# A two-layer graph network on one core: every second block's neighbour sum from gathered rows, and a second ring of 20 rows given back by twos

## The diff under test

Blocks with even numbers (25) keep the counts; their window loads, one-hots and histograms are spread over 32 steps, and their collect over the next 32. For the 24 odd blocks the first pass gathers the source rows from the first table: 35 indirect DMAs of 128 rows a block on POOL into a ring of ten rows, 35 selection matrices on VectorE (seven groups of five, two groups deep), and 35 float32 matmuls on TensorE. The sum with the rows kept in memory moves from POOL and ScalarE to VectorE (`features`), the lags of all work on a block's features grow by 30 steps or more, and the loop gets 32 more steps. The buffers `to_q` and `to_s3` are one deep where they were two deep, and the one-hot buffers hold two windows where they held four. In the second pass the ring has 20 rows where it had 18, and `MM` is 2 where it was 6.

```diff
-RG = 18
+RG = 20
...
-BATCHES = NB * WINS // FOUR
 STEPS = NB * WINS
+COUNTED = -(-NB // 2)
+FETCHED = NB // 2
+PAIR = 2 * WINS
+WINDOWS = COUNTED * WINS
+BATCHES = WINDOWS // TWO
+RG1 = 10
+SG1 = 5
+FIRST = 3 * WINS
...
-MM = 6
+MM = 2
...
-        half_r, half_l = AT[TAKE] * FOUR // 2, TAKE * P * FOUR // 2
-        hot1 = Xf[:, o:o + half_r + half_l]
-        o += half_r + half_l
+        half_r, half_l = AT[TAKE], TAKE * P
+        ring1 = Xf[:, o:o + RG1 * W].rearrange("p (k w) -> p k w", w=W)
+        o += RG1 * W
+        sel1 = Xf[:, o:o + 2 * SG1 * P].rearrange("p (h j e) -> p h j e", h=2, e=P)
+        o += 2 * SG1 * P
...
+            k = n % RG
+            return n // RG + 1 + (len(range(k, C * FETCHED, RG1)) if k < RG1 else 0)
...
-        def sources(w):
-
-            return range(NB * (w - 1) // (WINS - 1), NB * w // (WINS - 1))
+        def sources(s):
+
+            return range(NB * (s - 2) // (PAIR - 2), NB * (s - 1) // (PAIR - 2))
+
+        def fetched(s):
+
+            return range(C * (s - 2) // (PAIR - 2), C * (s - 1) // (PAIR - 2))
+
+        def summed1(n):
+
+            if n % C == C - 1:
+                return s_agg, 2 * (n // C) + 2
+            return s_fetched, (C - 1) * (n // C) + n % C + 1
...
-            for b in range(NB):
-                pool.wait_ge(s_old, 16 * (b + 1))
-                pool.wait_ge(s_out_agg, b + 1)
-                pool.tensor_tensor(old0[:, 0:DW], old0[:, 0:DW], junk[:, 0:DW], ALU.add).then_inc(s_opre, 1)
+            pool.wait_ge(s_edges, 16 * 3 * NB)
+            pool.wait_ge(s_part, NB)
+            for n in range(C * FETCHED):
+                if n >= RG1:
+                    pool.wait_ge(*summed1(n - RG1))
+                at = C * (2 * (n // C) + 1) + n % C
+                pool.indirect_dma_start(ring1[:, n % RG1, :], None, t1_d, bass.IndirectOffsetOnAxis(
+                    ap=srci[:, at:at + 1], axis=0)).then_inc(s_g[n % RG1], 16)
...
             def histogram(t):
 
-                n, j = t // FOUR, t % FOUR
+                n, j = t // TWO, t % TWO
                 bank = (psT, psY)[t % 2][:, 1, :]
                 if j == 0:
                     pe.wait_ge(s_r, n + 1)
                 if t >= 2:
                     pe.wait_ge(s_a, t - 1)
                 for c, (lo, hi) in enumerate(REACH):
-                    ins = nc.tensor.matmul(bank[:, lo * NB:hi * NB], hot_l[n % 2][:, TWO * c + j // TWO, :, j % TWO],
-                                           hot_r[n % 2][:, j // TWO, AT[c]:AT[c + 1], j % TWO], start=(c == 0), stop=(c == TAKE - 1))
+                    ins = nc.tensor.matmul(bank[:, lo * NB:hi * NB], hot_l[n % 2][:, c, :, j],
+                                           hot_r[n % 2][:, AT[c]:AT[c + 1], j], start=(c == 0), stop=(c == TAKE - 1))
                 ins.then_inc(s_h, 1)
 
             def collect(b, w):
 
-                bank = psE[:, b % 2, :]
-                if w == 1:
+                bank, i = psE[:, 0, :], b // 2
+                if w == 2:
                     if b >= 2:
-                        pe.wait_ge(s_out_agg, b - 1)
-                    pe.wait_ge(s_a, WINS * (b + 1))
+                        pe.wait_ge(s_opre, b - 1)
+                    pe.wait_ge(s_a, WINS * (i + 1))
                 for s in sources(w):
                     for part, (at0, wide) in enumerate(((0, DW), (DW + 1, D), (DW + 1 + D, D))):
-                        ins = nc.tensor.matmul(bank[:, 0:wide], adj[:, b % 2, s, :], parts_t[:, s, at0:at0 + wide],
+                        ins = nc.tensor.matmul(bank[:, 0:wide], adj[:, i % 2, s, :], parts_t[:, s, at0:at0 + wide],
                                                start=(s == part == 0), stop=(s == NB - 1 and part == 2))
-                if w == WINS - 1:
+                if w == PAIR - 1:
                     ins.then_inc(s_agg, 1)
+
+            def collect_rows(i, w):
+
+                if w == 2 and i >= 1:
+                    pe.wait_ge(s_opre, 2 * i)
+                for k in fetched(w):
+                    n = C * i + k
+                    if k % SG1 == 0:
+                        pe.wait_ge(s_sel, n // SG1 + 1)
+                    pe.wait_ge(s_g[n % RG1], 16 * (n // RG1 + 1))
+                    ins = nc.tensor.matmul(psE[:, 1, 0:DW], sel1[:, n // SG1 % 2, k % SG1, :], ring1[:, n % RG1, 0:DW],
+                                           start=(k == 0), stop=(k == C - 1))
+                    ins.then_inc(summed1(n)[0], 1)
...
-                for t in range(STEPS + 54):
+                for t in range(STEPS + 54 + PAIR):
                     b, w = t // WINS, t % WINS
-                    if t < STEPS:
-                        histogram(t)
-                    if 1 <= b <= NB and w >= 1:
-                        collect(b - 1, w)
-                    if b + 1 < NB and w == 6:
-                        turn_window(b + 1)
+                    i, k = t // PAIR, t % PAIR
+                    if i < COUNTED and k % 2 == 0:
+                        histogram(t // 2)
+                    if 1 <= i <= COUNTED and k >= 2:
+                        collect(2 * (i - 1), k)
+                    if t >= FIRST and (t - FIRST) // PAIR < FETCHED and (t - FIRST) % PAIR >= 2:
+                        collect_rows((t - FIRST) // PAIR, (t - FIRST) % PAIR)
+                    if b % 2 == 0 and i + 1 < COUNTED and w == 6:
+                        turn_window(i + 1)
                     if b < NB and w in (4, 9, 14):
                         move(b, w // 5)
                     for r in range(1, RANKS):
@@ -1023,15 +1063,15 @@
                                 rank_ones(RB * r + i)
                             if t == CYCLE * (r - 1) + 24 + 8 * i:
                                 rank_tri(RB * r + i)
-                    for m in at(t, 51):
+                    for m in at(t, 83):
                         feed_forward(m)
-                    for m in at(t, 48):
+                    for m in at(t, 80):
                         turn_ffn(m)
-                    for m in at(t, 39):
+                    for m in at(t, 71):
                         messages(m)
-                    for m in at(t, 36):
+                    for m in at(t, 68):
                         turn_features(m)
...
             def edge_hots(n):
 
-                b, j = n // FOUR, n % FOUR
+                b, j, first = n * TWO // WINS, n * TWO % WINS // FOUR, n * TWO % FOUR
                 if n >= 2:
-                    dve.wait_ge(s_h, FOUR * (n - 1))
+                    dve.wait_ge(s_h, TWO * (n - 1))
                 for c, (lo, hi) in enumerate(REACH):
                     many = (hi - lo) * NB
-                    v.tensor_tensor(hot_r[n % 2][:, :, AT[c]:AT[c + 1], :],
-                                    keyed_hi[:, b % 2, j, c, :].rearrange("p (g t) -> p g t", t=TWO).unsqueeze(2).broadcast_to(
-                                        [P, TWO, many, TWO]),
-                                    ramp[:, lo * NB:hi * NB, :].unsqueeze(1).broadcast_to([P, TWO, many, TWO]), ALU.is_equal)
+                    v.tensor_tensor(hot_r[n % 2][:, AT[c]:AT[c + 1], :],
+                                    keyed_hi[:, b % 2, j, c, first:first + TWO].unsqueeze(1).broadcast_to([P, many, TWO]),
+                                    ramp[:, lo * NB:hi * NB, :], ALU.is_equal)
                 v.tensor_tensor(hot_l[n % 2][:, :, :, :],
-                                keyed_lo[:, b % 2, j, :, :].rearrange("p c (g t) -> p (c g) t", t=TWO).unsqueeze(2).broadcast_to(
-                                    [P, TAKE * TWO, P, TWO]),
-                                ramp[:, 0:P, :].unsqueeze(1).broadcast_to([P, TAKE * TWO, P, TWO]),
-                                ALU.is_equal).then_inc(s_r, 1)
+                                keyed_lo[:, b % 2, j, :, first:first + TWO].unsqueeze(2).broadcast_to([P, TAKE, P, TWO]),
+                                ramp[:, 0:P, :].unsqueeze(1).broadcast_to([P, TAKE, P, TWO]), ALU.is_equal).then_inc(s_r, 1)
+
+            def pick_rows(n):
+
+                i, g = n // (C // SG1), n % (C // SG1)
+                if n >= 2:
+                    dve.wait_ge(*summed1(SG1 * (n - 1) - 1))
+                k = C * (2 * i + 1) + SG1 * g
+                for j in range(SG1):
+                    ins = v.tensor_scalar(sel1[:, n % 2, j, :], iof[:, :], dstf[:, k + j:k + j + 1], None, ALU.is_equal)
+                ins.then_inc(s_sel, 1)
+
+            def picked_at(n):
+
+                i, k = n // (C // SG1), SG1 * (n % (C // SG1))
+                return FIRST + PAIR * i + min(s for s in range(2, PAIR) if k in fetched(s)) - 3
...
-                if n >= 2:
-                    dve.wait_ge(s_sm, n - 1)
+                    dve.wait_ge(s_sm, n)
...
+                groups = {picked_at(n): n for n in range(FETCHED * C // SG1)}
+                for t in range(STEPS + 58 + PAIR):
                     b, w = t // WINS, t % WINS
+                    for m in at(t, 64):
+                        features(m)
+                    if t in groups:
```

(137 more changed lines are left out.)

31 lines of the change are left out of this document (12 added, 19 removed).

## What the kernel has to compute

```python
def _L0_gnn_ref(feat, W1, W2, b, src, dst):
    out_deg = jnp.maximum(jax.ops.segment_sum(ones, src, num_segments=n), 1.0)
    t1 = feat @ W1
    msg = t1[src] + feat[src] * feat[dst] @ W2
    msg = msg / (jnp.sqrt(out_deg[src]) * jnp.sqrt(out_deg[dst]))[:, None]
    agg = jax.ops.segment_sum(msg, dst, num_segments=n)
    embed = jnp.where(in_cnt[:, None] > 0, t1 + agg, 0) + b
    embed = jax.nn.leaky_relu(embed, negative_slope=0.01)
    return embed / jnp.maximum(jnp.linalg.norm(embed, axis=1, keepdims=True), 1e-12)

# _L1_gnn_ref: m = clifford_linear(h[src] * relation_emb[edge_type]) * gate * norm, summed by dst, then a linear layer
x = x + _L0_gnn_ref(_layernorm(x), L0_gnn_W1, L0_gnn_W2, L0_gnn_b, src, dst)
x = x + _L0_ffn_ref(_layernorm(x)[None], L0_ffn_weight, L0_ffn_bias)[0]
x = x + _L1_gnn_ref(_layernorm(x), edge_index, edge_type_500, ...)
x = x + _L1_ffn_ref(_layernorm(x)[None], ...)[0]
```

## Baseline

| | |
|---|---|
| time, median of 3 runs | 4038.91 us (4032.65 to 4038.93) |
| the profiled execution | time 4033.75 us, span 4032.0 us |
| busy over the span | PE 3611.4 us (90%), DVE 2919.9 us (72%), ACT 1128.0 us (28%), POOL 1700.5 us (42%) |
| chain that ended last | PE 45%, POOL 20%, DVE 20%, issue 9%, DMA 5% |
| granted TensorE clock, mean | 0.958 of full speed |

### Its profile

One profiled execution on the slowest core, in us unless ns is written; L12 is line 12 of the kernel. 1 busy time (PEld: TensorE's weight loads), 2 busy tenths in 40 slices (PEclk: granted clock), 3 DMA queues, 4 the chain that ended last, 5 costly groups with the idle time before them and its releaser, 6 DMA issues.

```text
span 4032.0 us, 76113 instructions
## 1 busy us (share of the span) xinstructions
PE 3611.4 (90%) x25820; PEld 2883.9 (72%) x25820; DVE 2919.9 (72%) x8351; ACT 1128.0 (28%) x2889; POOL 1700.5 (42%) x1782
## 2 busy tenths in 40 slices
PE   6829999999999999968899999999899999999985
PEld 6827888888888888845676776777677677777764
DVE  8989999999899999855565565556556555655654
ACT  4043444454444444420111111111111111111111
POOL 1000000000000000027777777777777777777770
PEclk9659999999999999979999999999999999999997
DMA  5220000000000000046555555555555555555542
GB/s 158 64 69 12 19 21 24 21 23 21 22 21 21 23 21 23 20 128 166 135 137 136 134 135 137 134 134 138 136 135 137 134 134 134 138 135 134 138 128 72
DMA packets 226258, 368.24 MB, mean 91 GB/s; under 512 B 67568, under 2 KB 170240, under 8 KB 225876
## 3 DMA queue, kind: packets, MB, share of 16 engines
q0 software_dynamic: 82320, 228.41, 22.5%
q1 hardware_dynamic: 124020, 117.94, 10.5%
q10 hardware_dynamic: 19536, 17.02, 1.4%
HBM read 328.20 MB, written 35.00 MB: 90 GB/s over the span
## 4 chain that ended last, share of the span: by engine, by line
PE 45%; POOL 20%; DVE 20%; issue 9%; DMA 5%; ACT 1%; DVEq 0%; POOLq 0%; SPq 0%; ACTq 0%
POOL arena L812 20%; PE psE L972 15%; PE psE L932 6%; DMA arena<-t_d,srci 5%; PE psE L1190 3%; PE psY L959 3%; DVE arena L1759 3%; PE psT L959 3%; DVE arena L1677 2%; PE psY L895 2%; PE psY L917 2%; PE psE L1054 2%; PE psT L917 2%; PE psY L1001 2%; DVE X L1784 1%
## 5 line engine op out<-in xcount | busy, mean ns | idle before, releaser
L812 POOL DMA_INDIRECT arena<-t_d,srci x1715 | 1634.4, 953 | 549.3 <-issue 520.9
L932 PE MATMUL psE<-arena 128*128 128x257 f32 x3430 | 1065.8, 392 | 81.5 <-DVE arena L1808 79.0
L972 PE MATMUL psE<-arena,X 128*128 128x256 bf16 (+1 forms) x7203 | 920.9, 274 | 0.0
L861 POOL TENSOR_TENSOR arena<-arena 128x257 f32<-128x257 f32 x49 | 54.0, 1102 | 1686.0 <-ACT arena L1427 1686.0
L972 PEld LDWEIGHTS psE<-arena,X 128*128 128x128 bf16 x7203 | 684.2, 98 | 106.2
L1808 DVE TENSOR_TENSOR arena<-arena,psY 128x257 f32<-128x257 f32 x857 | 350.2, 421 | 435.2 <-DMA arena<-t_d,srci 268.9
L1808 DVE TENSOR_TENSOR arena<-arena,psT 128x257 f32<-128x257 f32 x858 | 350.7, 421 | 425.2 <-DMA arena<-t_d,srci 242.0
L932 PEld LDWEIGHTS psE<-arena 128*128 128x128 f32 x3430 | 540.3, 194 | 159.4 <-DVE arena L1808 84.5
L917 PE MATMUL psT<-relw,arena 126*128 126x257 bf16 x2574 | 432.8, 277 | 14.9 <-DVE arena L1799 14.9
L917 PE MATMUL psY<-relw,arena 126*128 126x257 bf16 x2577 | 433.4, 277 | 0.0
L917 PEld LDWEIGHTS psT<-relw,arena 126*128 126x128 bf16 x2574 | 252.9, 98 | 162.3 <-DVE arena L1799 15.6
(11 more groups left out here) (349 smaller groups left out, 4843.3 us busy)
## 6 DMA issues: line engine op xcount, KB each, us to landing
arena<-types_d SPq DMA_DIRECT2D x245, 220.5 KB
arena<-t_d,srci POOLq DMA_INDIRECT x1715, 3.0
arena<-acc_d SPq DMA_DIRECT2D x98, 130.0 KB, 2.1
arena<-dst_p SPq DMA_DIRECT2D x784, 1.5 KB
arena<-src_p SPq DMA_DIRECT2D x784, 1.5 KB
acc_d<-arena ACTq DMA_DIRECT2D x1, 6370.0 KB, 22.7
t_d<-arena SPq DMA_DIRECT2D x7, 910.0 KB, 4.3
t_d<-arena SPq DMA_DIRECT2D x49, 130.0 KB, 2.0
```

The source lines that it names most:

```text
L812: pool.indirect_dma_start(gath[:, n % RG, :], None, t2_d, bass.IndirectOffsetOnAxis(ap=srci[:, n:n + 1], axis=0)).then_inc(s_g[n % RG], 16)
L932: ins = nc.tensor.matmul(psE[:, b % 2, 0:DW], sel[:, n // SG % 3, k % SG, :], gath[:, n % RG, 0:DW], start=False, stop=(k == C - 1))
L972: ins = nc.tensor.matmul(bank[:, 0:wide], adj[:, b % 2, s, :], parts_t[:, s, at0:at0 + wide], start=(s == part == 0), stop=(s == NB - 1 an ...
```

## A guess before measuring

The prediction took TensorE to bound the first pass, VectorE close behind, and POOL's gathers the second. With 96 us less over 24 pairs and about 25 us back in the drain, it forecast 3970 us, range 3900 to 4055.

## Timing with the edit

Change in run time: -2.4%.

The kernel after takes 3937.13 us (median; 3935.54 to 3942.90), the kernel before 4034.71 us in the same runs: ratio 0.9759, 95% interval 0.9749 to 0.977, 97.6 us faster. The profiled execution took 3938.29 us, with a span of 3936.2 us.

A forecast was written before the change was run, and what follows sets the result against it.

The forecast's parts named there:

- TensorE's sum per pair: First pass, TensorE: collect and histograms fall by 22 us, float32 matmuls add 15.5, leaving about 52 us a pair of blocks.
- VectorE's sum per pair: First pass, VectorE: one-hots fall about 10 us, window work 1.7; selections add 7.4, sums 0.9; about 50 us left.
- TensorE is the bound with VectorE close behind: First pass before the change: TensorE busy 393.5 and VectorE 364.5 of 400 us, POOL nearly free.
- A pair needs about 55 us, 4 us less each, 96 us less over the first pass's steps: First pass: three close engines, tied by two-deep buffers and a ten-row ring, need about 55 us; 4 us x 24 saved.
- A longer lag of each block's later work, about 25 us back: End of first pass: tails lag 30 steps more, so four blocks rather than two drain, costing about 25 us.
- The second pass does not change, the longer ring brings nothing: Second pass: POOL's gathers set the rate, 1.26 us a row, so finer return of a longer ring brings about nothing.
- The way to the other side, gathers slowed by VectorE's traffic until TensorE waits for rows: First pass: slow or uneven gathers, at 1.75 us a row, make a pair 61 us and the time 4110; slower had 0.20.

## Review

### Why the prediction was right

Forecast were 3970 us, with a range of 3900 to 4055 and "faster" at 0.73; measured were 3937 us. The main cause of the gain is that the first pass's steps became 141 us shorter because both engines that set its pace got less to do per pair of blocks: TensorE 50.7 us instead of 57.8, VectorE 50.0 instead of 53.9, so that a pair takes 53.7 us instead of 59.0. 45 us went back into a longer drain between the passes. That both engines had to be relieved is shown by leaving work out of the kernel before: matmuls left out brought 61.5 us, matmuls and one-hots left out 118 us.

- *TensorE's sum per pair* (22 us of collect and histograms away, 15.5 us of float32 matmuls in, 52 us left): right. The traces give 22.4, 15.4 and 50.7 us. What made it right was to take the rows' price from where the chain runs them back to back (0.44 us) and not from busy time over count (0.62 us), and to discount group busy times that overlap each other.
- *VectorE's sum per pair* (10 us of one-hots and 1.7 of window work away, 7.4 us of selections and 0.9 of sums in, 50 us left): right, 50.0 us. One-hots (10.1 away), selections (7.6) and sums (0.8) came as forecast. Two errors cancelled, by luck: only 0.7 us of window work went (busy time a pair, 1.3 to 0.7), but 0.7 us more went on an operation that the change does not make smaller, the first sorting comparison, 490 ns on average before and 371 ns after. It had been held up by POOL's sum, which the change moves to VectorE; the last section shows it.
- *TensorE is the bound with VectorE close behind*: right, and closer than it looks. VectorE was busy 91.5% of the steps before, but it is full at 95%. With 5.8 us a pair less work on TensorE alone (busy time, 57.8 to 52.1) the kernel before became only 61.5 us faster, though 170 us of matmuls had been left out, and VectorE stood at 95%. With VectorE's work cut by 3.9 us a pair as well it became 118 us faster. A change that relieved TensorE and put more than about 2 us a pair on VectorE should have lost; this is an estimate (95% of 59.0 us is 56.0, and VectorE had 53.9), and no run shows it.
- *A pair needs about 55 us, 4 us less each, 96 us less over the first pass's steps*: the pair takes 53.7 us, and the steps fell by 141. 24.5 pairs at 5.3 us are 130; the remaining 11 are probably, by the order of the work, those of the start, where blocks now pass 64 steps instead of 34 before their features are due, so that the first steps carry less; no run separates them. This term was too small by 45 us.
- *A longer lag of each block's later work, about 25 us back*: the right mechanism, too small by 20 us. Work that is put off stands at the end: the drain grew by 45 us, from 57.5 to 102.6. The kernel before with matmuls and one-hots left out, which has nearly the same work per pair and the short lag, took 3917 us against 3937, though its pair took 54.1 us against 53.7; so the longer pipeline costs 20 us net or somewhat more, an estimate. 11 to 13 us of the drain is one wait: VectorE stands 10.7 us for relation rows whose load stands in SyncE's queue behind the store of a finished block, and everything behind it in VectorE's order stands too. With that splitting moved 14 steps later the drain was 89 us and the kernel 3925 us. The two misses, 45 us more gain and 20 us more loss, cancel in part and leave 25 of the 33 us between forecast and result; 4 more are the kernel before itself, 4038.9 us then and 4034.7 in the runs beside the kernel after. Either miss alone would have left the sum inside the range (3925 or 3990), which is 155 us wide.
- *The second pass does not change, the longer ring brings nothing*: right. POOL issues a gather every 1.26 us in both kernels, 2155.6 and 2156.8 us from first to last, and with the old ring put back the time was 3935.6 us against 3937.1. The trace before had said so: POOL's "waits for TensorE", 22 us in 1600, came in pieces of at most 0.3 us, the gap that follows every gather anyway. Such a wait names the semaphore that came last and no lost time.
- *The way to the other side, gathers slowed by VectorE's traffic until TensorE waits for rows*: the slow gathers exist, but their price never reached TensorE. A gather of the first pass takes 1158 ns on average against 953 ns in the second pass. But TensorE never waited for a row in 400 to 1500 us: POOL's 720 gathers filled 831 us of 1100 and POOL waited 114 us for ring rows. At 41 us of gather time and 8 us of gaps a pair POOL has slightly less to do than VectorE (50.0) and TensorE (50.7).

One thing stays open in the kernel after: TensorE's new wait of 29 us in 1100 before the sorting matmuls. With four of five selection matrices of the kernel after left out, VectorE was busy only 88% (353 of 400 us) and TensorE still waited 25 us there, so the buffers that became one deep may cost something; no run tested it.

### What to carry to other kernels

When two engines are busy 98% and 92% of a stage, find the second one's ceiling before pricing relief of the first: gaps between small operations make it less than 100% (95% here), and the distance to it is all that relief of the first can bring. A swap of algorithms for half of the work paid here because it took from both engines and put the new cost on one that idled. A longer lag in a software pipeline moves work from the start to the end, where nothing hides waits that were free before; look there for loads queued behind stores.

### What the runs showed of the hardware

Indirect DMAs on POOL are held up beside VectorE's one-hot comparisons. In the kernel after, between 400 and 1500 us, 118 of 720 gathers took over 1.3 us (1.94 on average, up to 3.15), and all 118 had, 0.2 us after their start, one of three VectorE operations running: the bf16 or f16 `is_equal` TENSOR_TENSORs of L1816, L1819 and L1946. Of the 417 gathers below 1.0 us 48 had one. The f16 multiplies of L1944, TENSOR_TENSORs with two inputs in SBUF as well, ran at that instant beside 80 gathers, and none of these took more than 1.16 us. In the second pass, which has none of these comparisons, the longest of 1715 gathers took 1.11 us. The timeline shows one such case, POOL first:

```profile
699.63 1.00 POOL L884 DMA_INDIRECT X<-t_d,srci  x1 [0.30 <-issue]
700.93 2.73 POOL L884 DMA_INDIRECT X<-t_d,srci  x1 [0.30 <-issue]
703.97 0.95 POOL L884 DMA_INDIRECT X<-t_d,srci  x1 [0.31 <-issue]
```

VectorE in the same time:

```profile
700.12 1.06 DVE L1830 TENSOR_SCALAR X<-iof,dstf 128x128 f32<-128x128 f32 x5
701.10 1.16 DVE L1816 TENSOR_TENSOR relw<-arena 128x784 bf16<-128x784 f16 x3
702.17 0.55 DVE L1819 TENSOR_TENSOR relw<-arena 128x768 bf16<-128x768 f16 x1
```

The gather that starts just before the comparisons ends 0.9 us after the last of them, about what a whole gather takes. The comparisons themselves are not slowed: the one of 1536 elements took 952 ns before and after. The Trainium skill, page "SBUF — State Buffer", section "SBUF: two separate sides", states that VectorE and GpSimd share one pair of ports as an exclusive lock, held for a whole instruction by whichever starts first; it is taken by a VectorE operation in a two-port mode or, against a GpSimd operation that reads SBUF, by one with two SBUF inputs. The section adds that GpSimd cannot write its DMA descriptors while a VectorE operation in a two-port mode runs. The trace agrees in that a slow gather ends only after the VectorE operations beside it. It does not tell which of the two cases holds, and having two SBUF inputs is not enough by itself: the slow gathers stood beside the comparisons and none beside the multiplies. Which property of the comparisons does it (16-bit types, the broadcast) was not tested here, and neither was the effect with the comparisons gone; that they are the cause is argued from the coincidence.

It also happens the other way round. In the kernel before, POOL's sum of the kept rows (L861) held up VectorE's first sorting comparison. Between 400 and 1500 us 25 of 112 instances of L1898 overlapped that sum, and these 25 alone were slow: 0.90 to 0.92 us against a median of 371 ns, 13.4 us more in all or 0.7 us a pair, and each ended 0.23 to 0.24 us after POOL's operation. One of them, with POOL's operation first:

```profile
1054.01 1.31 POOL L861 TENSOR_TENSOR arena<-arena 128x257 f32<-128x257 f32 x1 [29.82 <-ACT arena L1427]
1054.64 0.91 DVE L1898 TENSOR_TENSOR X<-relw,arena 128x420 f16<-128x420 f16 x1
```

In the kernel after, where VectorE does the sum itself, the same comparison (L1941) took 371 ns on average over 124.
